# Row maxima of an attention kernel split into bf16 parts ahead of their transposition

## The diff under test

The turn leaves the ring, which now holds 32 places a pair. GpSimd splits the combined maxima as they lie (128 x 16) into columns 16 to 31 of three 32-wide operands; three bf16 matmuls with a negated identity turn them into rows 16 to 31 of each 32 of the value bank, behind the values of step 5 of the pair before; ScalarE copies 96 rows; one transfer a part lays both heads' rows. The lead is 7 units, the opening 46 places; three late products of the recurrent branch move into the opening, two products of the values out of it.

```diff
-LEAD_UNITS = 8
-TURN_PLACE = 4
-SPLIT_STEP = 4
-A_PLACES = 33
+LEAD_UNITS = 7
+A_PLACES = 2 * UNITS
+OPENING = A_PLACES + 2 * LEAD_UNITS
+OPENING_TURN = 36
+TURN_STEP = 5
...
-                  38: [("values", 2)], 41: [("values", 3)]})
-LATE_MIXED = {2: 6, 3: 7, 9: 8, 10: 9, 15: 10, 16: 11}
+FILL_JOBS.update({38: [("mixed", 6)], 40: [("mixed", 7)], 42: [("mixed", 8)]})
+LATE_JOBS = {2: ("mixed", 9), 3: ("mixed", 10), 9: ("mixed", 11), 10: ("values", 2), 15: ("values", 3)}
...
+                sp.wait_ge(turn_read, p + 1)
+                for i in some:
+                    sp.dma_start(q_tail[MAX_ROW + i:MAX_ROW + i + HALF + 1:HALF, s % 2, :],
+                                 max_rows[32 * i + 16:32 * i + 32, s % 2, :]).then_inc(max_in[s % 2], 16)
...
             def split_max(p, s):
-                pool.wait_ge(turn_read, p + 1)
...
+                left = max_left[:, s % 2, :]
+                m0, m1, m2 = (max_op[:, s % 2, i, 16:32] for i in range(PARTS))
+                pool.wait_ge(half_combined, p + 1)
                 if p >= 2:
-                    pool.wait_ge(b_ready, (p - 1) * 16 + 1)
+                    pool.wait_ge(turn_ps, p - 1)
+                g.tensor_copy(m0, left).then_inc(max_part, 1)
+                pool.wait_ge(max_part, p * 4 + 1)
+                g.tensor_tensor(left, left, m0, ALU.subtract).then_inc(max_part, 1)
+                pool.wait_ge(max_part, p * 4 + 2)
+                g.tensor_copy(m1, left).then_inc(max_part, 1)
+                pool.wait_ge(max_part, p * 4 + 3)
+                g.tensor_tensor(m2, left, m1, ALU.subtract).then_inc(max_part, 1)
...
+            def copy_turned(p):
+
+                act.wait_ge(turn_ps, p + 1)
+                if p >= 2:
+                    act.wait_ge(max_in[p % 2], 16 * PARTS * (p // 2))
+                a.copy(max_rows[:, p % 2, :], banks[0:32 * PARTS, PV_BANK, 0:P]).then_inc(turn_read, 1)
...
-                if k == TURN_PLACE:
-                    pe.wait_ge(half_combined, n)
-                    nc.tensor.transpose(dst[0:2 * KEY_TILES, 0:P], neg_max[:, (n + 1) % 2, :],
-                                        ident[:, :]).then_inc(a_ready, 1)
-                    return
...
+            def turn_max(p):
+
+                pe.wait_ge(max_part, p * 4 + 4)
+                for i in range(PARTS):
+                    last = mm(banks[32 * i:32 * i + 32, PV_BANK, 0:P], max_op[:, p % 2, i, :], neg_ident[:, :],
+                              start=(p == 0), stop=True, skip_group_check=True)
+                last.then_inc(turn_ps, 1)
...
+                if step == TURN_STEP + 1 and p + 1 < PAIRS:
+                    pe.wait_ge(turn_read, p + 2)
                 if step > 0:
                     values(p, s, step - 1)
                 elif p > 0:
                     values(p - 1, (p - 1) % SETS, KEY_TILES - 1)
+                if step == TURN_STEP and p + 1 < PAIRS:
+                    turn_max(p + 1)
```

More of the change, by code:

```diff
@@ L17 @@
 MAX_ROW = 32
-LEAD = 17
 UNITS = 16
-LEAD_UNITS = 8
-TURN_PLACE = 4
-SPLIT_STEP = 4
-A_PLACES = 33
+LEAD_UNITS = 7
[3 more added lines that the diff above has]
+TURN_STEP = 5
 PV_BANK, A_BANK = 4, 5
@@ L33 @@
 FILL_JOBS.update({15 + 2 * m: [("mixed", m)] for m in range(6)})
-FILL_JOBS.update({26: [("late", 0)], 28: [("late", 1)], 30: [("late", 2)], 31: [("late", 3)],
-                  38: [("values", 2)], 41: [("values", 3)]})
-LATE_MIXED = {2: 6, 3: 7, 9: 8, 10: 9, 15: 10, 16: 11}
-LATE_GATES = {12: 2, 18: 3}
+FILL_JOBS.update({26: [("late", 0)], 28: [("late", 1)], 30: [("late", 2)], 31: [("late", 3)]})
+FILL_JOBS.update({38: [("mixed", 6)], 40: [("mixed", 7)], 42: [("mixed", 8)]})
+LATE_JOBS = {2: ("mixed", 9), 3: ("mixed", 10), 9: ("mixed", 11), 10: ("values", 2), 15: ("values", 3)}
+LATE_GATES = {2: 2, 12: 3}
 LATE_SPLITS = {2: 0, 5: 1, 8: 2, 10: 3}
-LATE_VALUES = {7: 2, 9: 3}
+LATE_VALUES = {11: 2, 16: 3}
 SETS = 4
@@ L128, in build @@
         probs = sb("probs", [P, 4, 2, CHUNK])
[L130 to L135, removed]
+        half_max = sb("half_max", [P, 2, KEY_TILES * 2 * 2])
+        max_left = sb("max_left", [P, 2, KEY_TILES * 2])
+        max_op = sb("max_op", [P, 2, PARTS, 32], BF16)
+        max_rows = sb("max_rows", [32 * PARTS, 2, P], BF16)
         ctx_sb = sb("ctx_sb", [P, 2, CHUNK])
@@ L163, in build @@
         h2_carried = sem("h2_carried")
-        max_parts_ready = sem("max_parts_ready")
         ctx_copied = sem("ctx_copied")
@@ L247, in build @@
         half_combined = sem("half_combined")
+        turn_ps = sem("turn_ps")
         attn_ready = sem("attn_ready")
@@ L326, in build @@
         fill_order = ["h0", "h1", "h2", "h3", "v0", "v1"] + [f"kvr{m}" for m in range(6)]
-        fill_order += [f"late{j}" for j in range(CHUNKS)] + ["v2", "v3"]
+        fill_order += [f"late{j}" for j in range(CHUNKS)] + [f"kvr{m}" for m in range(6, 9)]
         def fill_bank(name):
@@ L343, in flat, with place_of @@
             return t[:, :, :].rearrange("p b t -> p (b t)")
[L345 to L356, removed]
+        def place_of(u):
             return u % 2, u // 4, u // 2 % 2
-        def exists(n, k):
-            return 1 <= n <= PAIRS if k == TURN_PLACE else n < PAIRS
         def jobs_at(step):
             here = [(name, q) for q in range(QUARTERS) for name, t in PRODUCT_STEP.items() if q * GAP + t == step]
-            return here + ([("mixed", LATE_MIXED[step])] if step in LATE_MIXED else [])
+            return here + ([LATE_JOBS[step]] if step in LATE_JOBS else [])
         ring, step_ring = [], []
[L369 to L372, removed]
+        ring += [("place", *divmod(at, A_PLACES)) for at in range(OPENING)]
         for step in range(STEPS):
@@ L378, in build @@
                 at = len(ring)
-                ring += [("place", n, k) for k in unit_places(unit) if exists(n, k)]
-                if unit == TURN_PLACE // 2 - 1 and exists(n, TURN_PLACE):
-                    ring.append(("place", n, TURN_PLACE))
+                if n < PAIRS:
+                    ring += [("place", n, 2 * unit), ("place", n, 2 * unit + 1)]
                 groups.append(range(at, len(ring)))
@@ L388, in ring_bank @@
             return bank(A_BANK + at % 3)
-        def is_turn(at):
-            return ring[at][0] == "place" and ring[at][2] == TURN_PLACE
         def filled(at):
             return sum(kind == "place" for kind, _, _ in ring[:at + 1])
-        def turned(at):
-            return sum(is_turn(i) for i in range(at + 1))
         def released(at):
             kind, name, q = ring[at]
-            if is_turn(at):
-                return turn_read, turned(at)
             if kind == "place":
-                return a_read, filled(at) - turned(at)
+                return a_read, filled(at)
             taken_by = {"mean": (centred2, q + 1), "var": (log_var_q, q + 1), "cr": (cr_step, 2 * q + 1),
-                        "cv": (gated, q + 1), "mixed": (kvr_read, q + 1)}
+                        "cv": (gated, q + 1), "mixed": (kvr_read, q + 1), "values": (v_read, q + 1)}
             return taken_by[name] if name in taken_by else (relu_ready, q * 4 + int(name[2:]) + 1)
@@ L448, in load_tails, with place_max @@
                     sp.dma_start(k_tail[last, s, :], head_parts(p, e, 1)[:, 2, :]).then_inc(tail_in[s], 16)
[L450 to L457, removed]
+            def place_max(p, s, some=range(PARTS)):
+                sp.wait_ge(turn_read, p + 1)
+                for i in some:
+                    sp.dma_start(q_tail[MAX_ROW + i:MAX_ROW + i + HALF + 1:HALF, s % 2, :],
+                                 max_rows[32 * i + 16:32 * i + 32, s % 2, :]).then_inc(max_in[s % 2], 16)
             def stage_v(p, s):
@@ L485, in _ @@
             stage_v(0, 0)
-            place_max(0, 0, heads=(0,))
+            place_max(0, 0, range(2))
             def one_step(p, step):
@@ L553, in _ @@
             g.memset(zero_c[:, :], 0.0)
-            g.memset(zero_rows[:, :], 0.0).then_inc(zeros_ok, 1)
+            g.memset(max_op[:, :, :, :], 0.0).then_inc(zeros_ok, 1)
             g.memset(hT[:, :, 0:1], 0.0)
@@ L621, in split_max @@
             def split_max(p, s):
-                rows_, res_ = max_rows[:, s % 2, :], max_res[:, s % 2, :]
-                m0, m1, m2 = (max_parts[:, s % 2, i, :] for i in range(PARTS))
-                pool.wait_ge(turn_read, p + 1)
+                left = max_left[:, s % 2, :]
+                m0, m1, m2 = (max_op[:, s % 2, i, 16:32] for i in range(PARTS))
+                pool.wait_ge(half_combined, p + 1)
                 if p >= 2:
-                    pool.wait_ge(b_ready, (p - 1) * 16 + 1)
[L627 to L633, removed]
+                    pool.wait_ge(turn_ps, p - 1)
[6 more added lines that the diff above has]
+                g.tensor_tensor(m2, left, m1, ALU.subtract).then_inc(max_part, 1)
             def clip(out_, low, high):
@@ L682, in branch @@
                     g.tensor_tensor(num[:, :, :], hi_y[:, :, :], v_q[:, :, :], ALU.mult).then_inc(y_terms, 1)
```

(74 more changed lines are left out.)

## What the kernel has to compute

```python
# attention branch; q, k, v, out each by _svd_moe(...)
q, k, v = (shp(q), shp(k), shp(v))                       # (2, 16, 1024, 8)
attn = softmax(einsum('bhsd,bhtd->bhst', q, k), axis=-1)
ctx = einsum('bhst,bhtd->bhsd', attn, v)
out = _svd_moe(ctx, oWm, oU, oS, oV, ob, top_idx, gates)
# recurrent branch
y = _wkv(time_decay, time_first, k, v)                   # scan over T
x = x + r * y
kk = square(relu(ck @ w_ck))
x = x + sigmoid(cr @ w_cr) * (kk @ w_cv)
# result
xn = _layernorm(x); x = x + attn_ref(xn) + ffn_ref(xn)
```

## The kernel as it stood

| | |
|---|---|
| median of 3 runs | 464.46 us (462.77 to 466.57) |
| profiled execution: time, span | 462.16 us, 460.4 us |
| granted TensorE clock, mean | 0.985 |
| TensorE busy | 430.5 us (93%) |
| VectorE busy | 369.1 us (80%) |
| ScalarE busy | 345.6 us (75%) |
| GpSimd busy | 207.4 us (45%) |
| chain that ended last | PE 73%, DVE 20%, ACT 3%, DMA 2% |

### Its profile

One profiled execution on the slowest core, in us unless ns is written; L12 is line 12 of the kernel. 1 busy time (PEld: TensorE's weight loads), 2 busy tenths in 40 slices (PEclk: granted clock), 3 DMA queues, 4 the chain that ended last, 5 costly groups with the idle time before them and its releaser, 6 DMA issues.

```text
span 460.4 us, 8465 instructions
## 1 busy us (share of the span) xinstructions
PE 430.5 (93%) x3192; PEld 142.5 (31%) x3192; DVE 369.1 (80%) x649; ACT 345.6 (75%) x469; POOL 207.4 (45%) x270
## 2 busy tenths in 40 slices
PE   1989979999999999998999999999999999999993
PEld 1744232222232223222323222222322222322152
DVE  8468897999999997798999789999978988960023
ACT  3447735878987798777688868878986977898762
POOL 5039580874471635482453457426364620523200
PEclk9998997999999999999999999999999999999998
DMA  7004303050515151403232322433332313010314
GB/s 234 9 8 55 40 5 32 7 72 10 70 16 72 15 68 18 62 8 54 29 59 25 60 24 30 53 50 32 52 32 24 57 18 47 1 36 7 111 47 158
DMA packets 46332, 20.82 MB, mean 45 GB/s; under 512 B 37460, under 2 KB 37588, under 8 KB 46292
## 3 DMA queue, kind: packets, MB, share of 16 engines
q1 hardware_dynamic: 45424, 19.60, 26.8%
q10 hardware_dynamic: 868, 0.69, 0.5%
HBM read 4.88 MB, written 5.24 MB: 22 GB/s over the span
## 4 chain that ended last, share of the span: by engine, by line
PE 73%; DVE 20%; ACT 3%; DMA 2%; issue 1%; SPq 0%; DVEq 0%
PE banks L1429 23%; PE banks L1418 17%; DVE neg_half L1164 16%; PE banks L1356 14%; PE banks L1388 8%; PE banks L1313 3%; ACT probs L977 2%; PE banks L1208 1%; DMA parts<-ctx_dram 1%; PE banks L1319 1%; PE banks L1347 1%; DVE run L1130 1%; PE banks L1247 1%; DMA x_sb<-in_x_dram 1%; PE banks L1296 1%
## 5 line engine op out<-in xcount | busy, mean ns | idle before, releaser
L1164 DVE TENSOR_REDUCE neg_half<-banks 128x1 f32<-128x512 f32 x512 | 318.3, 683 | 28.9 <-PE banks L1356 27.8
L977 ACT ACTIVATE probs<-banks 128x1024 f32<-128x1024 f32 x256 | 248.3, 1022 | 60.2 <-PE banks L1418 56.9
L1429 PE MATMUL banks<-probs,v_op 128*32 128x512 f32 x1024 | 137.3, 608 | 0.6 <-ACT probs L977 0.6
L1356 PE MATMUL banks<-k_main,q_main 64*128 64x512 bf16 x512 | 117.5, 388 | 5.4 <-DVE neg_half L1164 3.9
L1418 PE MATMUL banks<-q_main,k_main 64*128 64x512 bf16 x512 | 99.0, 380 | 2.8 <-issue 2.4
L1418 PE MATMUL banks<-q_tail,k_tail 35*128 35x512 bf16 x512 | 99.0, 380 | 0.0
L1356 PEld LDWEIGHTS banks<-k_main,q_main 64*128 64x128 bf16 x512 | 35.7, 93 | 155.3 <-DVE neg_half L1164 133.0
L1418 PEld LDWEIGHTS banks<-q_main,k_main 64*128 64x128 bf16 x512 | 25.8, 96 | 32.2 <-ACT probs L977 13.1
L1418 PEld LDWEIGHTS banks<-q_tail,k_tail 35*128 35x128 bf16 x512 | 25.7, 95 | 27.9 <-issue 1.1
L1429 PEld LDWEIGHTS banks<-probs,v_op 128*32 128x32 f32 x1024 | 20.2, 108 | 32.3 <-issue 28.4
L627 POOL TENSOR_TENSOR max_parts<-max_rows,zero_rows 16x128 bf16<-16x128 f32 x16 | 8.5, 528 | 47.0 <-ACT max_rows L898 47.0
(11 more groups left out here) (177 smaller groups left out, 429.1 us busy)
## 6 DMA issues: line engine op xcount, KB each, us to landing
ctx_dram<-ctx_sb SPq DMA_DIRECT2D x16, 256.0 KB, 2.0
q_main<-parts SPq DMA_DIRECT2D x60, 48.0 KB
k_main<-parts SPq DMA_DIRECT2D x60, 48.0 KB
parts<-ctx_dram SPq DMA_DIRECT2D x8, 256.0 KB, 4.3
mat_sb<-in_mats_dram SPq DMA_DIRECT2D x2, 768.0 KB, 5.3
q_tail<-max_parts SPq DMA_DIRECT2D x93, 2.0 KB
v_op<-V SPq DMA_DIRECT2D x16, 64.0 KB, 3.8
out_dram<-x_sb SPq DMA_DIRECT2D x4, 256.0 KB, 3.1
```

What stands on the lines that cost most here:

```text
L977: a.activation(probs[:, (2 * step + h) % 4, :, :], banks[:, 2 * h:2 * h + 2, :], ACT.Exp).then_inc(b_read, 1)
L1164: v.tensor_reduce(neg_half[:, n % 2, u:u + 1], ring_bank(at), axis=AX.X, op=ALU.max, negate=True).then_inc(a_read, 1)
L1356: mm(dst, q_main[HALF * e:HALF * (e + 1), s, P * c:P * c + P], k_main[HALF * e:HALF * (e + 1), s, CHUNK * h:CHUNK * h + CHUNK], start=True ...
L1429: last = mm(banks[g:g + 32, PV_BANK, :], v_op[:, s % 2, step, e, :], probs[:, (2 * step + h) % 4, e, :], start=(step == 0), stop=(step == ...
```

## A guess before measuring

TensorE and VectorE were taken as tied at 2.48 us a plain step, the cost lying in what breaks the rhythm. Terms 4.5 + 1.2 + 1.0 - 0.2 = 6.5 us took 464.5 to 458.0 us, range 453.5 to 462.5.

## Timing with the edit

Faster: a run takes 3.0% less time than it did.

The changed kernel takes 450.14 us (median of 4 runs, 448.59 to 451.13), the kernel before 463.62 us (median of 4 runs, one of them beside the changed kernel, 461.12 to 466.57). The ratio is 0.9704, 95% interval 0.9636 to 0.9772: 13.5 us less, where 458.0 us and at least 453.5 us were forecast.

What follows compares the result with a forecast made beforehand.

Steps and rivals of the forecast that it cites:

- The turn out of the ring: Step with the turn: removing its ring place, three small matmuls coming instead, saves 0.3 us a pair, 15 times: 4.5 us.
- The 0.49: Step with the turn: 1.98 us ahead of the values where a plain step has 1.49, 0.49 us too much.
- the halved transfers: Placing the split into the tails: three transfers of 0.63 us instead of six (3.99 us), leaving the later copy room.
- The opening: Opening: loses two maxima and its end goes by VectorE, 7.27 us of maxima in a row; 1.2 us less.
- The sixth product: Late products of about 1.05 us: one of six leaves the steps for the opening, in VectorE's shadow; 1 us less.
- Two places moved to a later step: Ring places: the two that move to a later step cost 0.2 us.
- The risk that was named: Steps 5, 6: TensorE waits if GpSimd or ScalarE is behind; about 0.8 us a pair, 470 us; slower by over 1% 0.09.

Runs made afterwards that it cites:

- the idle transposition in the ring: Changed kernel with an idle fp32 transposition put back into the ring, ahead of the scores of step 5, in 15 pairs: 465.51 us, ratio to the kernel before 1.006.

## Afterwards

### Why the prediction was right about the place and too small in its sum

The kernel works through 16 pairs of heads in 8 steps each (0 to 7). In a step TensorE fills four places, PSUM banks with scores that VectorE reduces to maxima, in a ring of three banks. The turn is the transposition of a pair's maxima, which had a place of its own in that ring. A plain step or pair has no product of the recurrent branch in it.

**The turn out of the ring: right in kind, too small in size.** The forecast was that TensorE and VectorE are tied at 2.48 us a step, and that the turn, sitting in a ring of three banks, breaks the tie. This is the main cause of the measured outcome: with an empty place put back at that point of 15 pairs, nothing computed and nothing copied, the kernel took 456.35 instead of 450.14 us, and step 4 of a plain pair 2.96 instead of 2.49 us (5.9 us in all pairs by the steps). With an idle fp32 transposition in that place step 4 was as long, 2.97 us, and the kernel took 458.31 us; outside the ring the same transposition cost 0.2 us a pair by the steps. So in a plain pair the 0.28 us of work hides in the wait that its place makes. The turn was also said to hold its bank until ScalarE has copied it; the empty place needs no copy and costs as much in a plain pair, so the copy was not what cost the time there.

The step of the prediction that failed first is the size of this term: it took 0.49 us as removed in step 4 and 0.3 us a pair as the net gain. Measured are 0.61 us removed in step 4 of a plain pair and 0.17 to 0.18 us added in step 5, 0.43 us a pair and 6.4 us in 15 pairs, against 4.5 us forecast. The 0.49 had been read from a step with a product ahead of it, where VectorE had caught up; in a plain pair step 4 took 3.10 against 2.49 us, as VectorE's 0.19 us combination lay on the chain as well. That combination now stands at the start of step 5, which is most of what is added there; the three small matmuls, estimated at 0.1 to 0.15 us, are 0.05 us of the chain. The empty place gives back 0.48 of the 0.61 us; no run shows the other 0.13 us by itself.

**The six transfers: a term that was missing.** The prediction used the halved transfers only to say that the later copy has room. That the kernel before waits for them stood at nothing in the sum. In it, three pair starts waited for the sixth transfer, 1.87 us in the longest case. With three transfers put into the kernel before and nothing else, these waits went, 3.0 us by the trace; its time was 460.31 against 462.46 us, with more time at 1.2 GHz in the trace.

**The opening: about right.** 1.2 us were expected from two maxima less. The profiled execution of the changed kernel gained 0.09 us from first place to first scores, with the clock at 1.2 GHz for 3.4 us more of its opening. A run with the same opening and the clock of the kernel before inside it (the idle transposition in the ring) went from first place to first scores in 32.5 us where the kernel before took 33.8: 1.3 us. This rests on one execution each.

**The sixth product: wrong.** It was to bring 1.0 us by leaving the steps for the opening, where VectorE's work would hide it. With the products back in their old places the kernel took 450.84 against 450.14 us, and of the 128 steps, counted through, step 16 grew by the 1.06 us that step 17 lost. TensorE was not the last in that stretch: ScalarE's exponentials, copy and weight were. Nor was the product hidden in the opening, which took 32.0 us with the products back and 32.5 us with them moved.

**Two places moved to a later step.** They were put at 0.2 us of loss. In pair 14, where they went, the stretch from step 3 to the end is 0.2 us longer than before, which fits; no run shows it by itself.

**The clock: not in the forecast, and not settled.** In the profiled executions 2.5 us lie in steps 1 and 2, where the kernel before ran at 1.2 GHz, and 1.9 us ahead of the first place, in code that the change leaves alone, where 8 idle matmuls take 0.55 us after and 0.97 us before (the granted clock reads 1.00 for both there, so this rests on the matmuls' times). Other variants of the changed kernel showed either picture: their first places came between 31.1 and 32.8 us, where the changed kernel had 30.9 and the kernel before 32.8. The fall in the first steps stands in all three profiles with the late products in their old places, and in one of five with them moved. By the mean clock of each run, 16 executions of the kernel before were at 0.970 to 0.985 and 4 of the changed one at 0.982 to 0.988, so some of the gain goes with the clock; which part of the change does it, if any, stays open.

**The risk that was named did not come.** TensorE now waits in order for GpSimd's split and ScalarE's copy. GpSimd's split took 1.06 us and was done 1.8 us ahead of its use in pair 0, and no step 5 or 6 is more than 0.18 us longer than in the kernel before.

Together the turn (6.4), the transfers (3.0) and the opening (1.3, at equal clock) are 10.7 us of the 13.5; 0.5 us are lost in single steps, and the rest of the profiled difference, 3.3 us, fits the clock.

### What to carry to other kernels

Where two engines are tied through a ring of few banks, expect a place that the consumer doesn't read to be paid with the wait for one more of its reads, even if it is empty (here 0.48 us for a read of 0.62). Small side jobs are then better off in spare rows of another bank, if one is free at that point, as the value bank was here. Look for the cost of such a job by putting an empty place in, not by the length of its instruction. And look at every pair start of a trace, not at a typical one: here a late last transfer showed in 3 of 15.

### What the runs showed of the hardware

- Three bf16 matmuls of 128 x 32 weights and 128 columns into three groups of 32 rows started 0.007 us apart and took 0.23 us together, 0.05 us of it on the chain; one fp32 transposition of 128 x 16 took 0.28 us, or 0.21 us on the chain where scores followed it.
- GpSimd took 0.20 to 0.22 us for an operation on 128 x 16 elements where 16 x 128 had mostly taken 0.42 to 0.45 us: the same count, fewer to a partition.
- Three transfers of two rows were issued in 1.68 us, six of one row in 4.00 us.
- The stretches at 1.2 GHz fell at different times in executions of nearly the same code: variants of the changed kernel had one from about 67 us (two of them) or from 58 to 60 us (two others), the changed kernel itself none between 37 us and its last 7 us; behind the start of the last step all of them have one.
- Idle bf16 matmuls of 128 x 128 weights and 128 columns started 0.056 us apart in the opening of the changed kernel and 0.107 us apart in that of the kernel before.
